# A two-layer decoder on eight cores: one pair of maxima per early step, and six tiles of the attention output quantised and projected ahead of the context

## The chip, the cores and the metric

The kernel is one program that runs on all 8 cores of one Trainium2 chip. Each core computes 128 of the 1024 output rows and repeats the first layer for all tokens (in an order that starts with its own batch). There is no traffic between cores. The time is device microseconds (us) of the slowest core.

## The reference, cut to what matters

x has 4 batches of 256 tokens of 256 features; `ctx_1024` is a second input with 128 features. Six blocks are added to x one after the other:

```python
x = x + attn0(layernorm(x))       # ternary weights, 8-bit activations per token, causal softmax, 16 heads of 16
x = x + scan0(ctx, layernorm(x))  # projection, convolution of 4 taps, softplus, 16 states per channel, gate silu(z)
x = x + ffn0(layernorm(x))        # ternary weights, squared relu with 8 bits
x = x + attn1(layernorm(x))       # own rows
x = x + cross1(layernorm(x), ctx) # 16 heads of 128 against the context
x = x + moe1(layernorm(x))        # 32 experts, 8 taken
```

The change touches the first two. Their core:

```python
sx = 127 / clip(max(abs(o), -1), 1e-5)            # o: attention output, one scale per token
out = (clip(round(o * sx), -128, 127) / sx) @ ternary(w_o).T
dt = softplus(dt_low @ w + b)                     # relu(v) + log(1 + exp(-abs(v)))
state = state * exp(dt * A) + (dt * u) * B        # per channel, state and token
y = sum_n(state * C) + D * u
```

## The kernel before

**The preamble (0 to 66 us).** The convolution runs on TensorE (PE) while VectorE (DVE) normalises and quantises x. GpSimd (POOL) builds constants, among them `SEL` (line 490), a 128x4096 table that picks a row and spreads it over partitions. DVE then forms queries and keys (`queries_keys`), and `dt` in a row of operations (lines 1067 to 1084): T1 = (T2 + 1) - 1, the negated `A2`, two subtractions, two additions, two more with the logarithm, and DTU = dt * u. Meanwhile ScalarE (ACT) rounds queries and keys to their high parts (line 662) and POOL subtracts these to get the low parts (`low_parts`, line 515). SyncE (SP) writes both parts to DRAM (`parts_out`) and reads them back as stacks for pairs of heads (`stacks`), in the order of its queue: parts of batches 0 and 1, stacks 0 and 1, parts of batches 2 and 3, stacks 2 and 3.

**The loop of 32 steps (66 to 238 us).** The scan of 16 states goes in halves of the tokens. Step m has, on DVE, `scan(m)` (line 1103), `read_out(m)` (line 1111, times C into PROD), `maxima(n)` (lines 1092 and 1095) and in every second step `attention_out`. POOL adds PROD to Y (`sum_states`, line 540) and prepares the input of scan m + 2 (`scan_inputs`, line 530). ACT computes the decays of step m + 1 (`decay`, line 685) and the exponentials of the scores (lines 705, 707). PE computes for pair n the scores whose maxima are wanted (`scores`), and for pair s, several steps later, the transposed scores minus the maxima (`scores_t`) and the values. Pairs are 32 (8 pairs of heads in 4 batches). `scores(n)` writes banks 1 and 0 for every n, so it waits for `maxima(n - 1)`. Before the change the steps 0, 1 and 2 each hold two pairs of maxima, and step m from 3 on the pair m + 3. Pair s is handled in step s + 2 up to step 28; steps 29, 30 and 31 hold the pairs 27 and 28, 29 and 30, and 31 (`PAIRS_AT`). Every fourth pair is a turnover: the maxima of the next four pairs go through `max_parts(g, 0..2)` on ACT and `max_rows(g, 0..2)` on PE.

**After the loop (238 to 284 us).** DVE quantises all 8 tiles of the attention output (`quantise(ATT)`), PE computes `context(0)` once the weights `wkv` have landed (they take the place of queries and keys, so SP issues them behind the last `scores_t`), then transposes the quantised tiles (`transpose_xq`), projects them (`wo_mm`) and goes on with contexts 1 to 3. ACT copies contexts out (`context`), copies one half of the transposed tiles (line 783) between contexts 0 and 1, and evaluates the gates (`gates(0)` after context 1, `gates(1)` after context 2). Then follow the gated sum, the feed-forward and the second layer, which the change leaves alone.

Each engine runs its list in order, and all order between engines is by semaphores (`ev(name)`); there is no planner. The constants `MAXIMA_AT`, `PAIRS_AT`, `LEAD` and `OFF` set which pair is in which step. `own(...)` makes an engine wait for its own last result.

Of the kernel before, what the change touches and what calls it, by code (L numbers as in the profile page):

```python
# [21 lines left out]
P = 128  # L22
B, S, D = 4, 256, 256
T = B * S // P
KD = D // P
# [61 lines left out]
def decoder(nc, a, out, parts, rows_b):  # L87
    with ExitStack() as ctx:
# [221 lines left out]
        def _(sp):  # L310
# [17 lines left out]
            def split_out(b, n, tile, part):  # L328

                ts = slice(b * S, (b + 1) * S)  # L330
                if n == 0:
                    sp.dma_start(parts[0][b, :, :, :, part].rearrange("v j d k t -> (v j d) k t"), tile[:, :, ts]
                                 ).then_inc(ev("parts%d" % (b % 2)), 16)
                else:
                    for k in range(KD):
                        sp.dma_start(parts[1][b, :, :, part, :, k].rearrange("v j d t -> (v j) d t"), tile[:, k, ts]
                                     ).then_inc(ev("parts%d" % (b % 2)), 16)
# [36 lines left out]
            def parts_out(b):  # L374
# [5 lines left out]
                split_out(b, 0, QT, 1)  # L380
                if b % 2 == 0:
# [6 lines left out]
            parts_out(0)  # L388
            parts_out(1)
# [4 lines left out]
            parts_out(2)  # L394
            parts_out(3)
            b_row(2)
            sp.wait_ge(ev("parts0"), 16 * 12)
            sp.wait_ge(ev("parts1"), 16 * 12)
# [3 lines left out]
            stacks(3)  # L402
            for s in range(0, 2 * NS, 2):
# [38 lines left out]
        def _(pool):  # L442
# [26 lines left out]

            pool.wait_ge(load["inw"], whole["inw"])  # L470
# [15 lines left out]
            own(pool.tensor_tensor(comb[:], identf[:, 0:2 * NS], identf[:, 2 * NS:4 * NS], ALU.add))  # L486
            own(pool.tensor_tensor(comb[:], comb[:], identf[:, 4 * NS:6 * NS], ALU.add))
            own(pool.tensor_tensor(comb[:, 0:8], identf[:, PART:PART + 8], identf[:, PART + 8:PART + 16], ALU.add))
            own(pool.tensor_tensor(comb[:, 0:8], comb[:, 0:8], identf[:, PART + 16:PART + 24], ALU.add))
            pool.tensor_scalar(SEL[:], comb[:].unsqueeze(2).broadcast_to([P, 2 * NS, P]), 1.0, 1.0, ALU.mult, ALU.mult  # L490
                               ).then_inc(ev("sel"), 1)
# [53 lines left out]
            pool.tensor_tensor(DTU[:, 0, half], DT[:, 0, half], U[:, 0, half], ALU.mult).then_inc(ev("dt_ready"), 1)  # L545
            pool.wait_ge(ev("dt_ready"), 2)
            scan_inputs(0)
            scan_inputs(1)

            for k in range(KD):  # L550
                own(pool.tensor_scalar(Y[:, k, :], U[:, k, :], pch[:, k, TAPS + 1:TAPS + 2], 1.0, ALU.mult, ALU.mult))
            for m in range(2 * NS):
# [3 lines left out]
                if m == 0:  # L556
                    pool.wait_ge(ev("dbu"), 3)
                    pool.wait_ge(ev("parts0"), 16 * 12)
                    pool.wait_ge(ev("parts1"), 16 * 12)
                    own(pool.memset(QSR[2][64:, 0].bitcast(F32), 0.0))  # L560
                    own(pool.memset(QSR[3][64:, 0].bitcast(F32), 0.0))
                    own(pool.memset(QSR[2][0:64, 1].bitcast(F32), 0.0))
                    pool.memset(QSR[3][0:64, 1].bitcast(F32), 0.0).then_inc(ev("zero"), 1)
# [36 lines left out]
        def _(act):  # L600
# [4 lines left out]

            act.wait_ge(load["w0"], whole["w0"])
# [48 lines left out]
            act.activation(T2, T1, ACT.Exp, scale=-1.0).then_inc(ev("dt_exp"), 1)  # L655
            act.activation(A2[:], pch[:, :, TAPS + 3:], ACT.Exp).then_inc(ev("a_exp"), 1)
# [8 lines left out]
            high_parts(0)  # L665
            high_parts(1)
# [1299 lines left out]
```

## Time and profile before

| | |
|---|---|
| median of 3 runs | 438.79 us (438.11 to 438.82) |
| the profiled execution | 439.57 us |
| its span, core 2, the slowest | 437.9 us |
| busy: PE, DVE, ACT, POOL | 343.8, 307.0, 230.6, 220.2 us |
| first scan starts | 66.36 us |
| last attention output on DVE ends | 238.3 us |
| feed-forward starts on PE | 281.1 us |

The span runs from the first to the last instruction of the slowest core; 1.7 us of the execution's time lie around it. All starts below are in us from its beginning. Cores 0 to 3 have a median span of 436.0 us and cores 4 to 7 of 432.3 us. A busy share over the whole span says little here, since the preamble, the loop, the stretch after it and the second layer each have another limit.

### The profile page before, as it was taken

Reading aid. Unit: us, or ns where it says so; the run is one execution under the profiler, and the core shown is the slowest. Engines: PE = TensorE matmul, PEld = TensorE weight load, DVE = VectorE, ACT = ScalarE, POOL = GpSimd, SP = SyncE. Lnnn points to the kernel's source line nnn. Section 1 sums busy time; section 2 is a strip of 40 time slices with the busy share of each in tenths; the row PEclk is TensorE's granted clock in tenths of the full one; section 3 lists DMA queues with packets and bytes.
Section 4 is the critical chain, followed back from the end, with each engine's and each line's share of the span. In section 5 each row is a group of like instructions: output and inputs, shape, how many; then the busy total and the mean of one; then the engine's idle time right before and its main releaser. Section 6 shows DMA issues by size and latency. Waiting matters only on the chain. (4 is left out here: it accounts for less than half of the span.)

```text
span 437.9 us, 5705 instructions; the slowest of 8 cores (427.8 to 437.9 us)
## 1 busy us (share of the span) xinstructions
PE 343.8 (79%) x1959; PEld 228.1 (52%) x1959; DVE 307.0 (70%) x562; ACT 230.6 (53%) x484; POOL 220.2 (50%) x170
## 2 busy tenths in 40 slices
PE   5998713797778878778675577889688998999997
PEld 2443312455445445445342234568467877896665
DVE  1989988589998989999936476799964213734322
ACT  2557912256665656575542167899544434662221
POOL 7560969959999898999943001057500000000000
PEclk9789955579997989899869596999998979899999
DMA  8903476323433434254004202200379322000000
GB/s 207 295 4 100 150 215 163 124 64 109 130 110 91 113 92 133 80 125 127 9 1 103 88 1 88 105 1 1 135 276 310 145 90 103 1 0 0 2 0 12
DMA packets 16270, 42.74 MB, mean 98 GB/s; under 512 B 2505, under 2 KB 7634, under 8 KB 14962
## 3 DMA queue, kind: packets, MB, share of 16 engines
q1 hardware_dynamic: 16242, 42.39, 31.6%
q8 instruction: 15, 0.25, 0.2%
q14 instruction: 13, 0.11, 0.1%
HBM read 37.99 MB, written 4.39 MB: 97 GB/s over the span
## 5 line engine op out<-in xcount | busy, mean ns | idle before, releaser
L540 POOL TENSOR_TENSOR Y<-Y,PROD 128x1024 f32<-128x1024 f32 x32 | 75.5, 2360 | 20.5 <-DVE PROD L1111 20.4
L1103 DVE TENSOR_TENSOR_SCAN DA<-decays,scan_mem 128x1024 f32<-128x1024 f32 x32 | 73.0, 2280 | 5.4 <-issue 3.0
L530 POOL TENSOR_TENSOR scan_mem<-DTU,QTC 128x1024 f32<-128x1024 f32 x32 | 75.6, 2364 | 1.2 <-DVE DTU L1084 1.2
L569 POOL TENSOR_TENSOR ny<-nv,halves_down 128x4 f32<-128x4 f32 (+1 forms) x8 | 7.2, 900 | 119.0 <-DVE nv L971 118.9
L685 ACT ACTIVATE decays<-UD,A 128x510 f32<-128x510 f32 x64 | 41.4, 678 | 35.8 <-DVE DA L1103 29.9
L1349 PE MATMUL bank<-PRT,ATTN 128*17 128x256 f32 (+1 forms) x256 | 28.4, 342 | 23.6 <-ACT PRT L707 13.3
L1349 PE MATMUL bank<-KST,QST 128*128 128x128 f32 (+1 forms) x128 | 30.8, 356 | 18.6 <-DVE MX L1095 12.8
L1111 DVE TENSOR_TENSOR PROD<-DA,bank 128x1024 f32<-128x1024 f32 x32 | 39.1, 1221 | 2.9
L1349 PEld LDWEIGHTS bank<-KST,QST 128*128 128x128 f32 x128 | 23.8, 231 | 26.8 <-DVE MX L1095 13.4
L1349 PEld LDWEIGHTS bank<-PRT,ATTN 128*17 128x17 f32 x256 | 12.0, 98 | 39.4 <-ACT PRT L707 33.6
L1349 PE MATMUL bank<-QST,KST 128*128 128x512 f32 x64 | 29.5, 461 | 0.0
L1092 DVE TENSOR_REDUCE MX<-bank 128x2 f32<-128x512 f32 x32 | 21.9, 685 | 7.5 <-PE bank L1349 7.5
L705 ACT ACTIVATE PRT<-bank 128x512 f32<-128x512 f32 x32 | 18.8, 588 | 11.1 <-PE bank L1349 10.6
L1349 PE MATMUL bank<-MR,SEL 128*128 128x128 bf16 (+1 forms) x128 | 22.7, 262 | 0.0
L697 ACT ACTIVATE MR<-bank 24x256 bf16<-24x256 f32 x24 | 9.0, 374 | 25.6 <-PE bank L1349 25.6
L1349 PE MATMUL bank<-BC,SEL 128*128 128x512 bf16 x32 | 13.3, 416 | 10.3 <-DVE PROD L1111 8.9
L1349 PE MATMUL bank<-causal,identb 128*128 128x256 bf16 x64 | 21.0, 328 | 0.0
L1349 PE MATMUL bank<-identf,MXR 128*24 128x128 f32 x96 | 18.8, 331 | 2.2 <-ACT MR L697 1.7
L1349 PE MATMUL bank<-identb,causal 128*128 128x256 bf16 x64 | 19.4, 302 | 0.0
L962 DVE BATCH_NORM_STATS2 stats<-X 128x6 f32<-128x256 f32 x32 | 11.1, 413 | 9.3 <-DMA X<-x_dram 9.1
L1349 PE MATMUL bank<-CFR,XN 128*128 128x512 f32 x64 | 16.4, 401 | 1.5 <-DVE XN L1178 1.5
L1338 DVE TENSOR_TENSOR PRT<-QTC,bank 128x384 f32<-128x384 f32 x8 | 4.4, 554 | 18.8 <-ACT QTC L925 18.8
(346 smaller groups left out, 866.2 us busy)
## 6 DMA issues: line engine op xcount, KB each, us to landing
QTC<-rows_b SPq DMA_DIRECT2D x16, 512.0 KB, 5.0
QST<-q_parts SPq DMA_DIRECT2D x64, 64.0 KB, 1.9
KST<-k_parts SPq DMA_DIRECT2D x16, 256.0 KB, 3.2
WEA<-we_dram SPq DMA_DIRECT2D x4, 768.0 KB, 8.9
QK<-wkv_dram SPq DMA_DIRECT2D x1, 2048.0 KB, 10.6
WQ<-wq_dram SPq DMA_DIRECT2D x1, 2048.0 KB, 8.2
UD<-wo_dram SPq DMA_DIRECT2D x1, 2048.0 KB, 8.9
X<-x_dram SPq DMA_DIRECT2D x1, 1024.0 KB, 7.4
```

Of the source, the lines that this page charges most:

```text
L530: pool.tensor_tensor(DBU[:, half].rearrange("p (k n) -> p k n", k=KD), DTU[:, :, cs], BROW[:, i % 2, cs].unsqueeze(1).broadcast_to([P, KD, ...
L540: pool.tensor_tensor(ys, ys, PROD[:, m % 2].rearrange("p (k b) l -> p k (b l)", k=KD), ALU.add).then_inc(ev("y_acc"), 1)
L569: pool.tensor_tensor(ny[:, t0:t0 + tiles], nv[:, t0:t0 + tiles], halves_down[:, 0:tiles], ALU.pow).then_inc(ev("root"), 1)
L685: ins = act.activation(DAP[:, 2 * k:2 * k + 2, 1:], DT[:, k, half * 512:half * 512 + 512].rearrange("p (b l) -> p b l", b=2)[:, :, 1:], AC ...
L697: act.activation(MR[PART:PART + 6 * GP, g % 2, :], bank[O_BANK][PART:PART + 6 * GP, 0:S], ACT.Copy).then_inc(ev("mr"), 1)
L705: act.activation(PX[:, s % 2, 0:2 * S], bank[KT0_BANK][:], ACT.Exp).then_inc(ev("exp0"), 1)
L962: ins = dve.bn_stats(stats[:, t, :], X[:, t, :])
L1092: dve.tensor_reduce(MX[:, g % 2, 1, 2 * u:2 * u + 2], bank[1][:].rearrange("p (j k) -> p j k", j=2), AX.X, ALU.max, negate=True)
L1103: dve.tensor_tensor_scan(ST.rearrange("p g l -> p (g l)"), decays[:], DBU[:, m % 2], 0.0, ALU.mult, ALU.add).then_inc(ev("scan"), 1)
L1111: dve.tensor_tensor(PROD[:, m % 2].rearrange("p (k b) l -> p k b l", k=KD), ST.rearrange("p (k b) l -> p k b l", k=KD), bank[C_BANK][:].re ...
L1338: own(dve.tensor_tensor(HE[:, g % 2, :], SG[:, g % 2, :], bank[3 + 2 * (g % 2)][:, 0:GW], ALU.mult))
L1349: return pe.matmul(o, l, r, start=start, stop=stop)
```

## The change

It does these things:

1. `SEL` is made by an ACT copy ahead of ACT's first absolute values; POOL's small sums for it move ahead of its taps.
2. The steps of `dt`: T1 = T2 + 1 and the negation of `A2` go to ACT; DVE uses `scalar_tensor_tensor` for (T1 - 1) - T2 and subtracts this from relu. DTU is computed in halves, so that `scan_inputs(0)` waits for the first half of the tokens only (`dt_first`).
3. D * u (`Y`) goes from POOL to ACT; the four memsets of the stacks 2 and 3 come ahead of POOL's loop.
4. SP writes queries of batches 0 and 1 and keys of batch 0, reads stacks 0 and 1, writes the other queries, then the other keys; stacks 2 and 3 no longer wait for all parts, and the keys of all batches are awaited ahead of SP's loop and at ACT's first `max_parts`.
5. Pairs 0 and 1 get scores and maxima ahead of the loop, pair 1 in banks 3 and 2, so that it does not wait for pair 0. Then pairs 2, 3 and 4 are in steps 0, 1 and 2, pairs 5 and 6 in step 3, 7 in step 4, as before from step 4 on.
6. In a turnover, ACT does `max_parts(g, 0)`, the decays, `max_parts(g, 1)`, the exponentials, `max_parts(g, 2)`. The parts of the ternary weights of steps 20 and 24 go to 26 and 27.
7. The attention outputs 13 and 14 move behind the scans of steps 30 and 31. DVE computes the levels of six tiles (`EARLY`) in step 29, ACT scales and rounds them in step 30, DVE makes them integers after step 31; the other two (`LAST`) are quantised after the last pair.
8. PE transposes the six tiles, projects them, transposes and projects the last two (banks 2 and 3), and only then computes context 0; ACT copies the transposed tiles out ahead of context 0.

```diff
+MAXIMA_AT = [[2], [3], [4], [5, 6], [7]] + [[m + LEAD - OFF] if m + LEAD - OFF < NPAIR else [] for m in range(5, 2 * NS)]
+EARLY, LAST = range(6), range(6, 8)
+SCORE_BANKS = ((1, 0), (KT1_BANK, KT0_BANK))
...
-            parts_out(0)
-            parts_out(1)
+            queries_out(0)
+            keys_out(0)
+            queries_out(1)
             sp.wait_ge(ev("parts0"), 16 * 6)
             sp.wait_ge(ev("zero"), 1)
             stacks(0)
             stacks(1)
-            parts_out(2)
-            parts_out(3)
+            queries_out(2)
+            queries_out(3)
+            for b in range(1, B):
+                keys_out(b)
...
+            act.wait_ge(ev("sel"), 1)
+            act.activation(SEL[:], comb[:].unsqueeze(2).broadcast_to([P, 2 * NS, P]), ACT.Copy).then_inc(ev("sel"), 1)
...
             high_parts(0)
+            act.wait_ge(ev("pre_exp"), 1)
+            act.activation(T1, T2, ACT.Identity, bias=onesf[:, 0:1]).then_inc(ev("rounded"), 1)
             high_parts(1)
...
             decay(0)
+            for k in range(KD):
+                ins = act.activation(Y[:, k, :], U[:, k, :], ACT.Copy, scale=pch[:, k, TAPS + 1:TAPS + 2])
...
                     if turnover:
                         max_parts(g, 0)
-                        max_parts(g, 1)
...
                     if turnover:
-                        max_parts(g, 2)
+                        max_parts(g, 1)
                     if s >= 0:
                         for kt in range(2):
                             exponentials(s, kt)
+                    if turnover:
+                        max_parts(g, 2)
+                if m == 30:
+                    act.wait_ge(ev("scales"), 3)
+                    for t in EARLY:
+                        act.activation(ATT[:, t, :], ATT[:, t, :], ACT.Identity, scale=sx[:, t:t + 1],
+                                       bias=magic[:, 0:1]).then_inc(ev("rounded"), 1)
...
+            for n in range(2):
+                maxima(n)
             for m in range(2 * NS):
                 scan(m)
+                if m >= 30:
+                    attention_out(m - 17)
                 read_out(m)
+                if m == 29:
+                    dve.wait_ge(ev("on0"), 12)
+                    levels(ATT, EARLY).then_inc(ev("scales"), 1)
...
-            pe.wait_ge(load["wkv"], whole["wkv"])
-            context(0)
+            pe.wait_ge(ev("mx"), NPAIR)
+            transpose_xq(T, EARLY, 0)
             pe.wait_ge(ev("exp0"), 2 * NPAIR)
-            keep_clock(5, 2)
-            transpose_xq(T)
             keep_clock(4, 2)
             pe.wait_ge(ev("xqt"), 4)
+            pe.wait_ge(ev("on0"), NPAIR // 2)
+            pe.wait_ge(ev("cm"), CREDIT + 32)
             for i in range(4):
+                if i == 3:
+                    transpose_xq(T, LAST, 2)
+                    pe.wait_ge(ev("xqt"), 6)
...
+            pe.wait_ge(load["wkv"], whole["wkv"])
+            context(0)
             for u in range(1, 4):
                 context(u)
```

## Rows read from the trace of the kernel before

**Rows 1.** Two stretches: length, busy us of PE, PEld, DVE, ACT, POOL, clock, DMA, GB/s
```profile
66.00:99.00 33.00, 21.55 (x103) 13.51 (x103) 25.44 (x29) 11.32 (x22) 26.77 (x17) 0.59 0.41 117
...
246.00:270.00 24.00, 18.75 (x75) 10.46 (x76) 12.72 (x38) 15.66 (x50) 2.05 (x2) 0.78 0.00 1
```

**Rows 2.** Timeline of the preamble: start, us, engine, line, what [idle before <- releaser]
```profile
13.17 3.60 POOL L490 TENSOR_SCALAR SEL<-comb 128x4096 bf16<-128x4096 f32 x1
13.18 3.60 DVE L951 TENSOR_TENSOR nt<-ny 128x8 f32<-128x8 f32 x1
19.90 8.67 PE L1349 MATMUL decays<-CTXP,DA 128*128 128x512 f32 x16
32.00 0.69 DVE L1002 COPY XNT<-bank 128x1024 bf16<-128x1024 bf16 x1 [1.27 <-PE bank L1390]
14.75 0.63 ACT L608 ACTIVATE UD<-QK 128x512 f32<-128x512 f32 x1 [5.75 <-DMA QK<-w_dram]
```

**Rows 3.** Timeline: the operations of dt on DVE, and the exponential on ACT
```profile
46.61 2.11 DVE L1067 TENSOR_SCALAR DA<-PROD 128x2048 f32<-128x2048 f32 x1
48.64 1.25 DVE L1069 TENSOR_SCALAR A<-A 128x32 f32<-128x32 f32 x1
49.81 3.42 DVE L1072 TENSOR_TENSOR DA<-PROD,DA 128x1024 f32<-128x1024 f32 x2
53.27 4.37 DVE L1076 TENSOR_TENSOR UD<-UD,DA 128x1024 f32<-128x1024 f32 x2
57.67 3.30 DVE L1080 TENSOR_TENSOR UD<-UD,Y 128x1024 f32<-128x1024 f32 x2
41.26 1.91 ACT L655 ACTIVATE PROD<-DA 128x2048 f32<-128x2048 f32 x1
```

**Rows 4.** Timeline of POOL from the low parts to D * u
```profile
43.90 2.51 POOL L515 TENSOR_TENSOR QK<-QK,XN 128x512 fp32r<-128x512 f32 x2 [10.09 <-ACT XN L662]
54.32 4.44 POOL L515 TENSOR_TENSOR QK<-QK,PRT 128x512 fp32r<-128x512 f32 x2
63.98 4.63 POOL L530 TENSOR_TENSOR scan_mem<-DTU,QTC 128x1024 f32<-128x1024 f32 x2 [1.16 <-DVE DTU L1084]
68.60 2.33 POOL L551 TENSOR_SCALAR Y<-UD,pch_xpw 128x1024 f32<-128x1024 f32 x2
```

**Rows 5.** Timeline: the first scores on PE and the first scan on DVE
```profile
60.12 0.80 PE L1349 MATMUL bank<-KST,QST 128*128 128x256 f32 x2 [5.81 <-DMA KST<-k_parts]
66.36 2.29 DVE L1103 TENSOR_TENSOR_SCAN DA<-decays,scan_mem 128x1024 f32<-128x1024 f32 x1 [2.45 <-POOL scan_mem L530]
```

**Rows 6.** Timeline of DVE: second maxima of step 0, first maxima of step 2
```profile
72.01 0.69 DVE L1092 TENSOR_REDUCE MX<-bank 128x2 f32<-128x512 f32 x1 [1.12 <-PE bank L1349]
85.76 0.69 DVE L1092 TENSOR_REDUCE MX<-bank 128x2 f32<-128x512 f32 x1 [2.64 <-PE bank L1349]
```

**Rows 7.** The steady loop: scans 5 and 28, scans by line, one turnover on ACT
```profile
98.96 2.28 DVE L1103 TENSOR_TENSOR_SCAN DA<-decays,scan_mem 128x1024 f32<-128x1024 f32 x1
210.11 2.28 DVE L1103 TENSOR_TENSOR_SCAN DA<-decays,scan_mem 128x1024 f32<-128x1024 f32 x1
L1103 DVE TENSOR_TENSOR_SCAN DA<-decays,scan_mem 128x1024 f32<-128x1024 f32 x23 | 52.4, 2280 | 3.0 <-issue 3.0
140.40 0.38 ACT L697 ACTIVATE MR<-bank 24x256 bf16<-24x256 f32 x1 [2.29 <-PE bank L1349]
```

**Rows 8.** Timeline of DVE: the attention output of step 29
```profile
225.20 0.21 DVE L1122 RECIPROCAL rden<-bank 128x8 f32<-128x8 f32 x1 [6.62 <-PE bank L1519]
```

**Rows 9.** The chain of waits behind the loop: start, us, what
```profile
235.41 10.59 DMA QK<-wkv_dram
...
246.04 3.80 PE decays L1349 x4
...
252.35 1.03 ACT XNT L783
...
253.43 3.65 PE bank L1349 x20
```

More of the change, by code:

```diff
@@ L545, in _ @@
             pool.tensor_tensor(DTU[:, 0, half], DT[:, 0, half], U[:, 0, half], ALU.mult).then_inc(ev("dt_ready"), 1)
+            pool.wait_ge(ev("dt_first"), 1)
+            scan_inputs(0)
             pool.wait_ge(ev("dt_ready"), 2)
-            scan_inputs(0)
             scan_inputs(1)
-            for k in range(KD):
-                own(pool.tensor_scalar(Y[:, k, :], U[:, k, :], pch[:, k, TAPS + 1:TAPS + 2], 1.0, ALU.mult, ALU.mult))
+            pool.wait_ge(ev("dbu"), 2)
+            pool.wait_ge(ev("q_parts"), 16 * 6)
+            own(pool.memset(QSR[2][64:, 0].bitcast(F32), 0.0))
+            own(pool.memset(QSR[3][64:, 0].bitcast(F32), 0.0))
+            own(pool.memset(QSR[2][0:64, 1].bitcast(F32), 0.0))
+            pool.memset(QSR[3][0:64, 1].bitcast(F32), 0.0).then_inc(ev("zero"), 1)
+            pool.wait_ge(ev("zero"), 2)
+            pool.wait_ge(ev("y_init"), 1)
             for m in range(2 * NS):
@@ L780, in _ @@
             act.wait_ge(ev("o_mm"), NPAIR)
+            for k in range(KD):
+                act.wait_ge(ev("xq_t"), 3 + k)
+                act.activation(XQT[:, k, 0:6 * P], bank[k][:].bitcast(BF16)[:, 0:6 * P], ACT.Copy
+                               ).then_inc(ev("xqt"), 1)
+            act.wait_ge(ev("xq_t"), 5)
+            act.activation(XQT[:, 0, 6 * P:], bank[2][:].bitcast(BF16)[:, 6 * P:], ACT.Copy).then_inc(ev("xqt"), 1)
             context(0)
-            act.wait_ge(ev("xq_t"), 3)
-            act.activation(XQT[:, 0, :], bank[0][:].bitcast(BF16), ACT.Copy).then_inc(ev("xqt"), 1)
             def gates(half):
@@ L1014, in _ @@
             dve.wait_ge(ev("ln0"), T)
-            quantise(XN)
+            quantise(XN, range(T))
             dve.wait_ge(load["own"], whole["own"])
@@ L1083, in _ @@
             dve.tensor_tensor(DTU[:, 0, half], DT[:, 0, half], U[:, 0, half], ALU.mult)
-            dve.tensor_tensor(DTU[:, 1], DT[:, 1], U[:, 1], ALU.mult).then_inc(ev("dt_ready"), 1)
+            dve.tensor_tensor(DTU[:, 1, half], DT[:, 1, half], U[:, 1, half], ALU.mult).then_inc(ev("dt_first"), 1)
+            half = slice(TOK // 2, TOK)
+            dve.tensor_tensor(DTU[:, 1, half], DT[:, 1, half], U[:, 1, half], ALU.mult).then_inc(ev("dt_ready"), 1)
             def maxima(n):
@@ L1532, in _ @@
             pe.wait_ge(ev("v_out0"), 4)
+            for n in range(2):
+                scores(n)
             for m in range(2 * NS):
@@ L1546, in _ @@
                     if first_of_slot:
-                        for n in (range(2 * m, 2 * m + 2) if m < 3 else (m + LEAD - OFF,)):
-                            if n < NPAIR:
-                                scores(n)
+                        for n in MAXIMA_AT[m]:
+                            scores(n)
                     first_of_slot = False
```

133 lines of the change are left out of this document (66 added, 67 removed).

## The prediction

> **What bounds the kernel now.** I read the chain of waits first, then one engine at a time in each stretch that the change touches. In the preamble the chain is PE until 32 us and DVE after that. DVE's copy at 32.00 waits 1.27 us for PE [rows 2], and PE has had no gap since the context landed at 10.87. From 32 to 61 us DVE has no gap, but its two-operand steps are slow: the six additions and subtractions on 1024 columns take 3.42 + 4.37 + 3.30 us, 1.85 us each [rows 3], while POOL's pairs of low parts on 512 columns go from 2.51 us to 4.44 us [rows 4]. Each slows the other. The first scan waits 2.45 us for its input [rows 5]. In steps 0 to 4 (66 to 99 us) nothing is full: DVE is busy 25.4 of 33 us and PE's clock is 0.59, mostly its lower level [rows 1]. There the second maxima of a step wait 1.12 us for scores that could only start behind the first, and step 2 waits 2.64 us for the first turnover [rows 6]. Steps 5 to 28 are bounded by DVE, with POOL hardly freer: 23 steps take 111.15 us, of which 3.0 us are waits of scans for decays [rows 7]. In step 29 DVE stands 6.62 us for the attention output before it may scan [rows 8]. Behind the loop the chain is the 10.59 us load of `wkv`, context 0, and then ACT, which is held by copy and projection between contexts 0 and 1 [rows 9]. The second layer is untouched.
>
> **SEL, 0 us.** The table costs POOL 3.60 us, and DVE's little product of 8 columns beside it takes the same 3.60 us instead of the 0.17 us of its neighbours [rows 2]: DVE stands still for it. Taking it away frees 3.4 us of DVE, yet DVE's scales wait for a mean that PE computes at 19.76 us behind the convolution, and PE reaches the transposes only after 8.67 us more of convolution [rows 2]. So at most 0.5 us appear, and these end in DVE's wait at 32.00. On ACT 4096 columns cost 3.8 us (twice the 1.91 us for 2048 [rows 3]) in a gap of 5.75 us [rows 2], shortened by 0.7 us because POOL's sums now precede the taps. 1.2 us of cover are left; if it were gone, each us would delay the absolute values and with them the mean. I take 0, bounds 0 to a loss of 1.
> The Trainium skill ("SBUF — State Buffer", "SBUF: two separate sides") says that VectorE and GpSimd take one pair of ports in turn and whole instructions block. The 3.60 us beside 3.60 us agree. By that rule the dt steps and the low parts form one queue, and freeing DVE of an operation shortens it only by what that operation held.
>
> **The dt steps, a gain of 1.9 us at the first scan.** DVE loses the 2.11 us step and the 1.25 us one [rows 3], 3.4 us in sum, but now waits for ACT: A2's two small operations, high parts of the first half (about 2.2 us), then T2 + 1 in 1.91 us, end at 47.7 instead of DVE's own start at 46.6. That leaves 2.3 us as the upper end. The lower end is 0: the 1.25 us is a 32-column operation that stood behind POOL, and POOL's eight low parts (1.25 us each alone, 2.2 us against DVE [rows 4]) are still there. Between them: 14.4 us from 46.6 to 61.0, less 1.4 us for the removed step alone and about 0.4 us for the low parts that POOL can finish while DVE waits, gives 12.6 us, so dt is complete at 60.2, a gain of 0.8. Then `scan_inputs(0)` needed the full DTU and came 3.0 us later; now two half operations and POOL's own half make 1.9 us. Gain 1.9, first scan input complete at 64.4. The rest hides: ACT's other high parts, logarithms and values end near 56, decays need dt. SP saves six of its writes ahead of stack 0 (53 instead of 54.93), so pairs 0 and 1 have scores by 62 and maxima by 64.5, just as the scan can start; before, scores came 5.2 us after the stack's issue [rows 5]. First scan at 64.5, bounds 62.7 and 66.5.
>
> **Steps 0 to 4, a gain of 3.4 us.** Steps 0 and 1 took 6.59 us each. Without the second maxima (1.09 us) and the stall (1.12 us [rows 6]) a step is 4.44 us, as the odd steps of the loop are: 2 x 2.15 = 4.3 us. POOL no longer has D * u (2.33 us [rows 4]), now on an idle ACT, but must do four memsets (2.2 us) before its loop; its inputs for scan 2 are complete at 73.6 against 73.4 wanted: 0.2 lost. The maxima saved were not dropped: step 3 now has two, the second behind the first on the same banks. Step 2 keeps its 2.64 us stall, as the turnover's chain ACT, PE, ACT is the same, and step 3 waits about 0.8 us for values and 1.1 us for the second scores. Steps 2 to 4 took 19.43 us and I get about 20.1. Sum 4.3 - 0.2 - 0.7 = 3.4 us. SP's keys (12 issues of 0.65 us) end near 70, stack 2 lands near 75 and is wanted near 79. Scan 5 starts at 93.7 instead of 98.96, 5.3 us earlier.
>
> **Steps 5 to 28, a gain of 2.5 us.** Scans, read-outs, maxima and outputs without a gap make 4.44 and 4.88 us in turn, 107.4 us for 23 steps against 111.15 [rows 7], so at most 3.7 us are to be had. The waits of scans come where PE is late in a turnover and ACT stands 2.29 us at `max_parts(g, 1)` with the decays behind it [rows 7]. The new order puts the decays first. Part returns as a wait of the read-out for `c_rows`, which stands behind `max_rows(g, 2)`. POOL needs 4.66 us per step itself, so nothing beyond is possible. Bounds 0 and 3.7.
>
> **Steps 29 to 31, a gain of 1.3 us.** Here and behind the loop I give times as if step 29 began at 214.99 as before. DVE need not stand 6.62 us [rows 8]: levels of six tiles (1.7 + 0.8 us) and scan 30 fit in it. But the end is set by the attention pairs on PE and ACT. Exponentials ahead of `max_parts(7, 2)` bring pair 27 0.9 us forward, and a scan 30 that is early lets the decays of step 31 stand no longer ahead of pair 29, 0.4 us more. ACT's six scalings (6 x 0.38 us) fall between pairs 30 and 31 and take 0.6 us from the last pair, though not from `scores_t(31)`, behind which SP issues `wkv`: its landing goes from 246.0 to 244.7. Bounds 0 and 2.5.
>
> **Behind the loop, a gain of 5.8 us more.** Six tiles' transposes start at 237, their projection ends near 240.7, the last two tiles at 242.2: all before `wkv` lands, where before quantising alone ran to 245.6. Context 0 follows at 244.7. It took 3.80 us at the lower clock [rows 9] and takes 1.9 us at the upper, as contexts 1 to 3 do. PE now stands only 2.5 us before it, where in this trace the clock fell 2 to 3 us after the last matmul; I take 2.8 us, 1.0 gained. Between contexts 0 and 1 ACT loses the copy of 1.03 us [rows 9] and the 3.73 us in which it stood for the 20 matmuls of 3.65 us [rows 9]: 4.75 us. Layer statistics for the gates are ready at 246.8 and 251.7 and wanted at 252 and 258, so contexts, gates and the rest keep their lengths. 1.0 + 4.8 = 5.8 us. Bounds 4.5 and 6.8.
>
> **Sum.** 1.9 + 3.4 + 2.5 + 1.3 + 5.8 = 14.9 us off the profiled execution's 439.57, so 424.7; that execution stood 0.8 us above the median of the runs, so 424.0 is what I give.
>
> **Rivals.**
> - *The early steps give nothing back (0.2).* The first scan stays near 66 because POOL's low parts and SP's queue bind as before, and step 3 pays for steps 0 and 1: at PE's lower clock one pair of scores is 1.6 us, values 1.5 us. For it: clock 0.59 [rows 1]. Against: 2.2 us per step leave by count. Early gain 1 to 2 instead of 5.3, the time 428.
> - *The loop is paced by POOL and ACT, no gain there, and the last steps none (0.14).* POOL's two operations are 4.66 us, equal to DVE's mean. Then 2.5 + 1.3 go: 428. Together with the one above 431.
> - *More is gained (0.2).* The low parts do not bind (1.5 more), the loop loses all its stalls (1.2), context 0 runs at the upper clock (0.9): 420.5.
> - *Slower (0.03).* `MR` of the next four pairs comes later than it did: `max_parts(g, 1)` behind the decays and `max_parts(g, 2)` behind the exponentials hold `values(s)` and the next scores in each of 7 turnovers. To cancel 14.9 us each must cost over 2.1 us; 2.3 us give 440. In the trace decays end about when PE has `max_rows(g, 1)` ready, so I see 0 to 0.5.
> - *The change does not do what it says (0.03).* The six tiles are not projected before the context, if ACT's scaling in step 30 delays them past 244.7: behind the loop only 1 us is gained, 429. They have 4 us of slack.
>
> **How the numbers follow.** 0.4 for the forecast within 422 to 426, the rest as above. The unknown ends added singly give 419.5 to 430; that I take as the range. A measurement of this kernel tells about 0.2% (0.9 us) from no change. Only the slower rival and half as much of unknown causes are at or above 438.
>
> **What would show it.** Right: DVE's 8-column product at 0.17 us and its copy still at 32; dt complete near 60 and first scan near 64.5; scan 2 at 73.7, scan 5 near 94; fewer waits of scans ahead of decays; projections before the load lands near 237 (in the new time), and no ACT wait between contexts 0 and 1. Wrong: first scan at 66, a stall over 1.5 us in step 3, `c_rows` late in each turnover, or gates that wait for the statistics.

## The result, and the profile after

The changed kernel takes **422.83 us** (median of 4 runs, 422.62 to 424.11) against 438.81 us for the kernel before (438.11 to 441.09), a ratio of 0.963 with a 95% interval of 0.959 to 0.967. The forecast was 424.0 us with a range of 419.5 to 430. The total came out near the forecast although its terms did not: one stage went the other way, and two others gave more than I had given them. In some executions the cores of one die or of both show a lower granted clock and take longer, so whole kernels are compared further down by the longer span of two neighbouring cores that both have a mean granted clock of at least 0.895, called a pair.

The page of after, its slowest core 3; the rows behind this one are of that core unless a sentence names another:

```profile
span 420.9 us, 5706 instructions; the slowest of 8 cores (414.3 to 420.9 us)
PE 339.0 (81%) x1954; PEld 225.7 (54%) x1954; DVE 303.1 (72%) x560; ACT 243.3 (58%) x497; POOL 214.2 (51%) x167
```

Against 343.8, 307.0, 230.6 and 220.2 us before, no engine lost more than 6 us of work. The 17.0 us of span are therefore waits and order, and must be looked for stage by stage. I call step m the stretch from scan m to scan m + 1. The table sets marks on DVE beside each other: medians over the eight cores, then the profiled slowest cores (2 before, 3 after).

| stage, us | before | after | change | slowest cores |
|---|---|---|---|---|
| first scan starts | 64.62 | 62.86 | -1.8 | 66.36 to 63.70: -2.7 |
| scan 0 to scan 5 | 32.17 | 27.82 | -4.4 | 32.60 to 30.10: -2.5 |
| scan 5 to scan 28 | 111.37 | 106.97 | -4.4 | 111.15 to 106.93: -4.2 |
| scan 29 to last attention output | 22.88 | 24.89 | +2.0 | 23.05 to 25.99: +2.9 |
| last attention output to last gate | 26.63 | 18.88 | -7.8 | 29.26 to 18.87: -10.4 |

The last column adds up to 16.8 of the 17.0 us. The rest of the program keeps its length. The medians hide a spread: before, the stretch from scan 5 to scan 28 took 107.24 to 114.43 us on the eight cores, and after, 106.93 to 108.23 us.

**Preamble.** Timeline (start, us, engine, line, what, [idle before <- releaser]), answering to [rows 2, 3, 5]:

```profile
13.28 0.17 DVE L976 TENSOR_TENSOR nt<-ny 128x8 f32<-128x8 f32 x1
9.96 3.61 ACT L614 ACTIVATE SEL<-comb 128x4096 bf16<-128x4096 f32 x1
45.99 3.63 DVE L1102 SCALAR_TENSOR_TENSOR DA<-DA,PROD 128x1024 f32<-128x1024 f32 x2 [0.87 <-ACT DA L678]
49.66 4.39 DVE L1106 TENSOR_TENSOR UD<-UD,DA 128x1024 f32<-128x1024 f32 x2
54.09 4.37 DVE L1110 TENSOR_TENSOR UD<-UD,Y 128x1024 f32<-128x1024 f32 x2
63.70 2.29 DVE L1136 TENSOR_TENSOR_SCAN DA<-decays,scan_mem 128x1024 f32<-128x1024 f32 x1 [0.38 <-POOL scan_mem L538]
```

The 8-column product is back at 0.17 us. `dt` still costs 12.4 us of DVE in three pairs (11.1 us before, and 3.4 us more for the two small steps that are gone): the last pair went from 3.30 to 4.37 us, because POOL's low parts run beside most of it, until 57.4 us (before, until 58.8 beside a pair that began at 57.67). The scan's wait for its input fell from 2.45 to 0.38 us.

**Early steps and loop.** PE's wait for stack 2 in step 2, then windows (length, busy us of PE, PEld, DVE, ACT, POOL, clock, DMA share, GB/s) for scan 0 to 5 and 5 to 28, then the scans of the loop grouped by line, answering to [rows 1, 7]:

```profile
79.88 0.80 PE L1391 MATMUL bank<-KST,QST 128*128 128x256 f32 x2 [1.60 <-DMA KST<-k_parts]
63.70:93.80 30.10, 18.86 (x97) 11.24 (x96) 23.45 (x24) 11.28 (x22) 24.10 (x14) 0.66 0.52 143
93.80:200.73 106.93, 84.33 (x635) 54.67 (x635) 104.46 (x115) 69.50 (x143) 106.72 (x47) 0.95 0.36 112
L1136 DVE TENSOR_TENSOR_SCAN DA<-decays,scan_mem 128x1024 f32<-128x1024 f32 x24 | 54.7, 2278 | 0.0
```

Steps 0 and 1 together take 9.35 us where they took 13.19 (medians, and within 0.03 us in every core). No scan waits in the loop, where 3.0 us of waits stood before. POOL is busy 106.72 of 106.93 us and DVE 104.46: the loop is now at the pace of these two, and as long as their work stays the same another order of PE and ACT has next to nothing left to win there.

**Last steps.** Timeline of steps 29 to 31, and three windows, answering to [rows 8]:

```profile
205.62 2.28 DVE L1136 TENSOR_TENSOR_SCAN DA<-decays,scan_mem 128x1024 f32<-128x1024 f32 x1
209.12 1.75 DVE L1014 TENSOR_REDUCE am<-XN 128x6 f32<-128x1536 f32 x1
210.90 0.76 DVE L1015 TENSOR_SCALAR am<-am 128x6 f32<-128x6 f32 x1
211.92 2.05 DVE L1017 TENSOR_SCALAR sx<-sx 128x6 f32<-128x6 f32 x1
214.12 2.29 DVE L1136 TENSOR_TENSOR_SCAN DA<-decays,scan_mem 128x1024 f32<-128x1024 f32 x1
216.54 0.29 DVE L1156 TENSOR_TENSOR XN<-bank,rden 128x128 f32<-128x128 f32 x1
216.98 1.48 PE L1391 MATMUL bank<-PRT,ATTN 128*17 128x256 f32 x8 [1.94 <-DVE XN L1156]
225.72 3.05 ACT L779 ACTIVATE XN<-XN,magic,sx 128x256 f32<-128x256 f32 x6
229.56 0.84 PE L1391 MATMUL bank<-PRT,ATTN 128*17 128x256 f32 x8 [1.63 <-ACT PRT L719]
212.00:213.00 1.00, 0.72 (x3) 0.49 (x3) 1.00 (x1) 0.23 (x1) 1.00 (x1) 0.73 0.02 8
213.00:214.00 1.00, 1.00 (x6) 0.71 (x6) 0.97 (x1) 0.02 (x1) 0.95 (x1) 0.50 0.00 0
212.00:226.00 14.00, 10.76 (x48) 5.72 (x50) 8.81 (x10) 5.03 (x11) 4.31 (x2) 0.52 0.01 2
```

A step of 6 columns takes 2.05 us (the same step on two tiles later takes 0.17). The levels fill 209.12 to 214.12, scan 30 follows, and attention output 13, now behind that scan, comes at 216.54 while PE waits 1.94 us for it. So it is in all eight cores: the levels take 5.0 us, output 13 starts 10.9 us after scan 29, although PE has its input ready 7.1 to 8.0 us after that scan, and PE waits 1.9 to 3.3 us for it.

PE's granted clock from 212 to 226 us is 0.52, nearly all at the lower of its two levels. It fell in the microsecond from 212, and PE's wait began only at 215.0, so in this core the wait is not what brought it down. Core 3 is also the extreme: in the same stretch of the other seven cores the clock is 0.64 to 0.88. In those seven it falls 2 to 4.5 us after the wait begins. Which part of the 2.0 us is the wait and which the clock, no row separates.

**Behind the loop.** Timeline of SP and PE, answering to [rows 9], and the length of the load in the profiled core before and after, then in core 1 before (queue, KB, us from issue to landing):

```profile
227.97 0.35 SPq L315 DMA_DIRECT2D QK<-wkv_dram  x1
231.17 0.83 PE L1432 MATMUL bank<-identb,XNT 128*128 128x128 bf16 x12
233.33 1.48 PE L1391 MATMUL bank<-W0T,XNT 128*128 128x256 bf16 x12 [0.47 <-ACT XNT L804]
235.50 0.61 PE L1391 MATMUL bank<-W0T,XNT 128*128 128x256 bf16 x4 [0.46 <-DVE XNT L1036]
235.94 1.88 PE L1391 MATMUL decays<-QK,CTXP 128*128 128x512 f32 x4
237.66 1.88 PE L1391 MATMUL bank<-QK,CTXP 128*128 128x512 f32 x4
QK<-wkv_dram SPq DMA_DIRECT2D x1, 2048.0 KB, 10.6
QK<-wkv_dram SPq DMA_DIRECT2D x1, 2048.0 KB, 7.6
QK<-wkv_dram SPq DMA_DIRECT2D x1, 2048.0 KB, 7.4
```

Context 0 takes 1.88 us instead of 3.80 and context 1 follows it at once. The load of `wkv` took 7.6 us from issue to landing and landed at 235.57 beside the last projection: PE waits for it on one core only, by 0.17 us. That it took 10.59 us before belongs to core 2 and not to that kernel: the other seven cores had 7.4 to 9.1 us, the eight cores after have 7.5 to 8.4, and the kernels of the experiments have cores at 10 us again. So about 2.6 us of the 10.4 in the last column above are this one slow load (10.59 against the median of 8.0), and the medians, 7.8 us, are the better measure.

### The profile page after: what moved, and what is told of

It is laid out like the page before. It is cut to its first block, busy times and chain, and to the rows that moved or that the text cites. A ratio compares the mean times of both kernels' runs of the same rounds, so it can differ in the third digit from the quotient of the medians.

```text
span 420.9 us, 5706 instructions; the slowest of 8 cores (414.3 to 420.9 us)
## 1 busy us (share of the span) xinstructions
PE 339.0 (81%) x1954; PEld 225.7 (54%) x1954; DVE 303.1 (72%) x560; ACT 243.3 (58%) x497; POOL 214.2 (51%) x167
## 4 chain that ended last, share of the span: by engine, by line
PE 28%; DVE 11%; ACT 9%; issue 2%; POOL 1%; ACTq 0%; DVEq 0%
PE bank L1391 20%; PE decays L1391 4%; ACT sqj L796 2%; DVE rm L1245 2%; PE decays L1760 1%; ACT ATTN L790 1%; PE bank L1719 1%; DVE UD L1250 1%; ACT PROD L815 1%; ACT XN L779 1%; PE bank L1850 1%; ACT XN L828 1%; PE decays L1921 1%; DVE XN L1220 1%; DVE DA L1136 1%
## 5 line engine op out<-in xcount | busy, mean ns | idle before, releaser
L548 POOL TENSOR_TENSOR Y<-Y,PROD 128x1024 f32<-128x1024 f32 x32 | 75.5, 2361 | 16.8 <-DVE PROD L1144 16.7
L1391 PE MATMUL bank<-KST,QST 128*128 128x128 f32 (+1 forms) x128 | 29.1, 342 | 12.7 <-DMA KST<-k_parts 10.0
L1391 PEld LDWEIGHTS bank<-KST,QST 128*128 128x128 f32 x128 | 22.6, 220 | 20.7 <-issue 16.6
L1391 PE MATMUL bank<-identf,MXR 128*24 128x128 f32 x96 | 17.4, 312 | 4.1 <-ACT MR L709 2.8
L987 DVE BATCH_NORM_STATS2 stats<-X 128x6 f32<-128x256 f32 x32 | 11.1, 414 | 9.4 <-DMA X<-x_dram 9.2
L950 ACT ACTIVATE QTC<-bank 128x384 f32<-128x384 f32 x8 | 3.9, 490 | 21.4 <-PE bank L1391 21.4
```

The source lines that it names most:

```text
L548: pool.tensor_tensor(ys, ys, PROD[:, m % 2].rearrange("p (k b) l -> p k (b l)", k=KD), ALU.add).then_inc(ev("y_acc"), 1)
L987: ins = dve.bn_stats(stats[:, t, :], X[:, t, :])
L1391: return pe.matmul(o, l, r, start=start, stop=stop)
```

## The experiments

I compare the marks above, as medians over eight cores of one profiled execution with the range, and name a whole time where it is telling. The second measure is the median over the pairs: 419.6 us for the kernel after (16 pairs). The experiments ran on three chips, none of them with enough pairs of the kernel after itself, so I take nothing from a difference of pairs under 1 us. All kernels below are the kernel after with one edit, unless said.

**The kernel after again.**

> The changed kernel itself once more, beside the others of this call, as their base. Both theories: 422 to 424.5 us, 14.5 to 17 us under the kernel before. If TensorE's clock between 6 and 16 us stays at its upper level on all cores, as in its first trace (the kernel before fell to 0.7 on cores 2, 3, 5 and 6 there), the 1.9 us by which its preamble was early repeat; if that was chance, some cores fall here too.

Measured: lowest time 422.4 us; scan 0 to 5 took 27.83 us (27.64 to 30.48), the loop 107.24, steps 29 on 24.25 (22.98 to 26.01), the part behind 19.03. TensorE's granted clock from 6 to 16 us, which the expectation leaves open, is 1.00 on seven of the eight cores and 0.66 on one, where the kernel before had 0.83 on five. These are the spreads against which the others are read.

**The order within a turnover as before.**

```diff
                     if turnover:
                         max_parts(g, 0)
+                        max_parts(g, 1)
...
                     if turnover:
-                        max_parts(g, 1)
+                        max_parts(g, 2)
...
-                    if turnover:
-                        max_parts(g, 2)
```

> Part 6 undone: at a turnover ACT does max_parts 0 and 1 ahead of the decays and max_parts 2 ahead of the exponentials, as before. Theory (the order took the waits for decays away): 3 to 4.5 us slower than the changed kernel, steps 5 to 28 take 110 to 111.5 us instead of 106.9, the scans wait some 3 us. Rival (the waits went because the clock stays at its upper level in this run, or because ACT's other work moved): 0 to 1 us slower.

Measured: the 23 steps take 112.75 us (108.34 to 113.71) against 107.24 on the same chip; the other stages move by less than 1 us. The pairs have 423.3 us (5 pairs) against 419.6. The scans wait again, in core 0 (scans of the loop, grouped by line):

```profile
L1135 DVE TENSOR_TENSOR_SCAN DA<-decays,scan_mem 128x1024 f32<-128x1024 f32 x23 | 52.5, 2281 | 3.7 <-issue 3.7
```

So ACT's order alone carries the loop's gain of 4.4 us: undoing it costs 5.5. In core 0 the scans wait 3.7 us and the maxima another 2.3 us for PE; in the kernel after neither waits.

**SEL on POOL, whole, and SEL on POOL with its four sums left early.**

```diff
-            act.wait_ge(ev("sel"), 1)
-            act.activation(SEL[:], comb[:].unsqueeze(2).broadcast_to([P, 2 * NS, P]), ACT.Copy).then_inc(ev("sel"), 1)
...
+            pool.tensor_scalar(SEL[:], comb[:].unsqueeze(2).broadcast_to([P, 2 * NS, P]), 1.0, 1.0, ALU.mult, ALU.mult
+                               ).then_inc(ev("sel"), 2)
```

> Part 1 undone: SEL and its four sums on POOL behind the memsets, as before. Theory of the prediction (DVE waits for the mean anyway): 0 to 0.5 us slower than the changed kernel, and DVE's copy near 30.1 stays. Rival (the four sums ahead of the taps delay PE's last tap work by 0.5 us, PE then stands less than 1.9 us ahead of the convolution, and its clock does not fall): the clock falls to 0.7 between 12 and 16 us on some cores, their copy comes at 32, and the time is 1.5 to 2 us longer.

> The kernel after with SEL built on GpSimd again, but with its four sums still ahead of the taps. Theory (VectorE is held by the write on GpSimd, 3.6 us in the trace before): VectorE's copy of the normalised input stays near 30 us on cores with TensorE at its upper clock, as with SEL on GpSimd whole; time 1 to 2 us above after. Rival (TensorE waits late taps and its clock falls for that): the copy comes at 28 to 29 us on those cores, time as after.

Measured: with SEL on POOL DVE's copy never starts before 29.78 us (median 30.31), with the sums early never before 29.99 (30.80); with SEL on ACT it comes from 27.80 on in the one chip (29.86) and from 28.02 on in the other (30.52). Counted over all kernels here, the copy starts before 29.5 us in 39 of the 88 cores with SEL on ACT and in none of the 24 with SEL on POOL. The timeline of core 7 with the early sums, and then core 0 of the kernel after:

```profile
12.69 3.63 POOL L500 TENSOR_SCALAR SEL<-comb 128x4096 bf16<-128x4096 f32 x1
12.89 3.45 DVE L976 SCALAR_TENSOR_TENSOR nt<-nt,nv 128x8 f32<-128x8 f32 x1
19.96 0.15 DVE L1045 TENSOR_SCALAR swi<-bank 128x4 f32<-128x4 f32 x1
29.99 0.67 DVE L1035 COPY XNT<-bank 128x1024 bf16<-128x1024 bf16 x1
```

```profile
18.03 0.16 DVE L1046 TENSOR_SCALAR swi<-bank 128x4 f32<-128x4 f32 x1 [1.41 <-PE bank L1391]
28.06 0.67 DVE L1036 COPY XNT<-bank 128x1024 bf16<-128x1024 bf16 x1
```

With SEL on POOL the scales wait for nothing: DVE itself is late, by the 3.4 us for which it stood. With SEL on ACT they wait for PE. So the block of DVE is what counts and not the place of the sums. On a core with a granted clock of 1.00 from 10 to 28 us (core 0 of the kernel after) the copy gains 1.9 us and the first scan 1.7 (earliest 62.39 and 62.60 against 60.70 and 60.95); on the others (0.81 in core 2 before, 0.90 in core 3 after) PE ends later anyway, and the medians of the first scan (63.23 with SEL on POOL, 63.72 without) show nothing. No difference in the whole time is shown: 418.9 us over 17 pairs against 419.6. The Trainium skill ("SBUF — State Buffer", "SBUF: two separate sides") says that GpSimd and VectorE share a pair of ports that one of them holds at a time; by that rule 3.63 us on POOL beside 3.45 on DVE is one instruction waiting out the other, and the traces agree.

**The maxima's schedule as before.**

```diff
-MAXIMA_AT = [[2], [3], [4], [5, 6], [7]] + [[m + LEAD - OFF] if m + LEAD - OFF < NPAIR else [] for m in range(5, 2 * NS)]
+MAXIMA_AT = [[0, 1], [2, 3], [4, 5], [6], [7]] + [[m + LEAD - OFF] if m + LEAD - OFF < NPAIR else [] for m in range(5, 2 * NS)]
...
-SCORE_BANKS = ((1, 0), (KT1_BANK, KT0_BANK))
+SCORE_BANKS = ((1, 0), (1, 0))
...
-            for n in range(2):
-                maxima(n)
...
-            for n in range(2):
-                scores(n)
```

> Part 5 undone: no scores ahead of the loop, two pairs of maxima in each of steps 0, 1 and 2, all in banks 1 and 0. Theory (each stall and each moved reduction counts, but the first turnover and step 3 give some back): scan 2 comes 4.0 to 4.5 us later after scan 0 than in the changed kernel, scan 5 3 to 4.5 us later, the time 3 to 4.5 us longer. Rival (stack 2 lands at 79.8 us and sets the end of step 2 in any case): only 1 to 2 us longer.

Measured: scan 0 to 5 takes 32.18 us (31.82 to 32.62), as before the change (32.17), against 27.83. Steps 0 and 1 take 13.19 us again, and steps 2 to 4 18.99 instead of 18.48. The first scan comes at 64.58 us (63.72 in the kernel after on the same chip, within its spread of 60.70 to 64.68), and the loop keeps its 107.24. The one change of schedule is the whole of that stage, 4.3 us. Timeline of core 2: the old wait of the second maxima [rows 6] is back.

```profile
70.19 0.69 DVE L1125 TENSOR_REDUCE MX<-bank 128x2 f32<-128x512 f32 x1 [1.13 <-PE bank L1389]
83.95 0.69 DVE L1125 TENSOR_REDUCE MX<-bank 128x2 f32<-128x512 f32 x1 [2.64 <-PE bank L1389]
```

**The two small steps of dt on DVE again.**

```diff
+            dve.tensor_scalar(T1, T2, 1.0, 1.0, ALU.add, ALU.subtract).then_inc(ev("rounded"), 1)
+            dve.tensor_scalar(A2[:], A2[:], -1.0, None, ALU.mult).then_inc(ev("pre_exp"), 1)
...
-                ins = dve.scalar_tensor_tensor(T1[:, k], T1[:, k], 1.0, T2[:, k], ALU.subtract, ALU.subtract)
+                ins = dve.tensor_tensor(T1[:, k], T1[:, k], T2[:, k], ALU.subtract)
```

> Half of part 2 undone: DVE computes T1 = (T2 + 1) - 1 and negates A2 itself, ACT does not. Theory (one port for DVE's two-operand steps and POOL's low parts, so little is freed): first scan 0.3 to 1.3 us later than in the changed kernel (63.7 us), and the time as much longer. Rival (operations taken off DVE count in full, less the wait for ACT): 2.3 us longer.

Measured: from the copy to the first scan 33.80 us (33.76 to 33.85) against 32.90 (32.66 to 32.93) in the next kernel, on the same chip with this part as in after: 0.9 us. In the whole time it is lost: lowest 420.62 us, and 418.8 over 10 pairs. The timeline of core 0 shows what the two steps cost:

```profile
45.70 1.22 DVE L1098 TENSOR_SCALAR DA<-PROD 128x2048 f32<-128x2048 f32 x1
46.83 1.28 DVE L1100 TENSOR_SCALAR A<-A 128x32 f32<-128x32 f32 x1
48.02 2.35 DVE L1103 TENSOR_TENSOR DA<-DA,PROD 128x1024 f32<-128x1024 f32 x2
```

Both together are 2.5 us here and the pair behind them 2.35 us, 4.9 in all. After, the pair alone is 3.49 us on core 0, where it need not wait, and 3.63 behind a wait of 0.87, 4.5 us, on core 3: between 1.4 and 0.4 us less. The other half of the change to `dt`, the product in halves, was not undone.

**Context 0 ahead of the projections, as before.**

```diff
             keep_clock(4, 2)
+            pe.wait_ge(load["wkv"], whole["wkv"])
+            context(0)
             pe.wait_ge(ev("xqt"), 4)
...
-            pe.wait_ge(load["wkv"], whole["wkv"])
-            context(0)
```

> Half of part 8 undone: PE waits for wkv and computes context 0 ahead of the projection of the six tiles, everything else as changed (ACT still copies the tiles out before context 0). Theory (the place of context 0 matters since projection and quantising of the last tiles then stand between contexts 0 and 1): gates end 2 to 4 us later, the time 2 to 4 us longer. Rival (the gain behind the loop comes from the early quantising alone): 0 to 1 us longer.

Measured: last attention output to last gate 22.90 us (19.90 to 25.88) against 18.88, and against 19.12 to 19.88 in the other kernels on the same chip; 422.6 over 12 pairs; lowest time 426.34. Timeline of core 5:

```profile
233.48 3.78 PE L1391 MATMUL decays<-QK,CTXP 128*128 128x512 f32 x4 [5.24 <-DMA QK<-wkv_dram]
240.55 1.88 PE L1391 MATMUL bank<-QK,CTXP 128*128 128x512 f32 x4
```

PE stands 5.24 us for the load, and context 0 then takes twice its time, 3.78 us at the lower clock. This core has a slow load (9.9 us); on the other seven PE stands 1.4 to 5.1 us for it, and context 0 takes 2.0 to 3.8. The order is worth 3 to 4 us of the 7.8. What remains is not taken apart: the early quantising of six tiles, which this kernel keeps, was not undone by itself, and the last attention output comes 3.6 us behind the load's issue instead of 2.6 (core 3 after, core 2 before), a microsecond that the last steps lost and this stage gets back.

**The levels of six tiles behind step 31 instead of step 29.**

```diff
+                if m == 31:
+                    dve.wait_ge(ev("on0"), 12)
+                    levels(ATT, EARLY).then_inc(ev("scales"), 1)
...
-                if m == 29:
-                    dve.wait_ge(ev("on0"), 12)
-                    levels(ATT, EARLY).then_inc(ev("scales"), 1)
```

> The levels of six tiles move on DVE from behind read-out 29 to behind scan 31. Theory (in the changed kernel they take 5.0 us instead of 2.5, because POOL holds the shared port, and with scan 30 they hold attention output 13 back, for which PE stands 1.94 us at the values of pair 28): scan 30 near 209.3 instead of 214.1, attention output 13 near 213.3 instead of 216.8, the time 1.5 to 3 us shorter. Rival (the last pairs are set by PE at its lower clock, and ACT's scaling then waits for the later levels): within 0.7 us.

Measured: scan 29 to 30 takes 3.72 us instead of 8.50, scan 29 to the last attention output 21.34 (20.59 to 23.58) instead of 24.49 and 24.84 in the two kernels above on the same chip. Of 12 pairs the median is **415.7 us** (414.7 to 417.8). The kernel above with dt on DVE has 418.8 there: 3.1 us more, of which at most the 0.9 us is its own. Timeline and windows of core 2:

```profile
204.66 2.29 DVE L1136 TENSOR_TENSOR_SCAN DA<-decays,scan_mem 128x1024 f32<-128x1024 f32 x1
210.19 0.29 DVE L1156 TENSOR_TENSOR XN<-bank,rden 128x128 f32<-128x128 f32 x1
214.88 1.73 DVE L1014 TENSOR_REDUCE am<-XN 128x6 f32<-128x1536 f32 x1
217.07 0.17 DVE L1017 TENSOR_SCALAR sx<-sx 128x6 f32<-128x6 f32 x1
201.00:211.00 10.00, 8.10 (x48) 4.62 (x49) 6.23 (x6) 4.18 (x9) 8.26 (x4) 0.66 0.00 1
211.00:225.00 14.00, 9.17 (x77) 5.32 (x77) 11.10 (x22) 9.35 (x20) 4.71 (x2) 1.00 0.29 97
```

The small step is back at 0.17 us. Attention output 13 starts 7.4 to 9.7 us behind scan 29, 0.2 us after PE has its input ready, instead of 10.9, and PE no longer waits for it. The granted clock of the last 14 us here is 1.00; over the eight cores it is 0.83 to 1.00 in that stretch, where the kernel after has 0.52 to 0.88. In the 10 us ahead of it the clock of this core is 0.66, so it too has a stretch at the lower level, only earlier.

**Stack 2 read earlier by SP, alone.**

```diff
-            for b in range(1, B):
+            for b in range(1, B - 1):
                 keys_out(b)
-            b_row(2)
...
             stacks(2)
+            keys_out(3)
+            b_row(2)
             stacks(3)
```

> SP reads stack 2 ahead of the keys of batch 3 and of row 2 of B. Theory (in the changed kernel stack 2 lands at 79.8 us, and PE stands 1.60 us for it in step 2): that wait goes, step 2 takes 7.3 instead of 8.85 us, the time is 1 to 1.6 us shorter. Rival (the keys of batch 3 land later, ACT's first max_parts waits for them, and nothing is won): within 0.5 us or longer.

Measured: step 2 (scan 2 to 3) takes 10.89 us (10.26 to 11.31) against 7.2: worse. ACT, core 4:

```profile
74.04 0.24 ACT L707 ACTIVATE MXR<-MX 128x48 f32<-128x48 f32 x1 [4.82 <-DMA k_parts<-QK]
```

ACT waits for all keys there, and the last keys are now written behind the stack.

**That wait moved, and then both.**

```diff
                     if s == 0:
-                        act.wait_ge(ev("parts0"), 16 * 6)
-                        act.wait_ge(ev("k_parts"), 16 * 12)
                         max_parts(0, 0)
...
                     if s >= 0:
+                        if s == 0:
+                            act.wait_ge(ev("parts0"), 16 * 6)
+                            act.wait_ge(ev("k_parts"), 16 * 12)
                         for kt in range(2):
                             exponentials(s, kt)
```

The second and third kernels also have the reduction of the levels behind scan 30, its small steps behind scan 31 and, on DVE behind step 31 and in place of ACT's scaling, the following (the third has the stack's edit above besides):

```diff
+            for t in EARLY:
+                ins = dve.tensor_scalar(ATT[:, t, :], ATT[:, t, :], sx[:, t:t + 1], MAGIC, ALU.mult, ALU.add)
```

> Only ScalarE's wait for stack 2's even half (k_parts) is moved: from ahead of the maxima's parts of step 0's row to ahead of the exponentials of row 0. Theory (the wait holds ScalarE's maxima, and with them everything behind; in the trace after, core 3, it ended 1.7 us of ScalarE's idle time): steps 2 to 3 take about 7.2 us on every core instead of 7.2 to 9.5, and the time is 0 to 1.5 us under the kernel after. Rival (TensorE's decays of batch 2 wait for the same load anyway, 1.60 us, landing at 79.8): steps 2 to 3 stay as spread as after, time unchanged within 0.5 us.

> The wait moved as in c1, the reduction of the levels behind scan 30 and its small operations behind scan 31, and the scaling of the six early tiles on VectorE behind the last read-out instead of on ScalarE (3.05 us there). Theory (the levels under the shared port cost step 30, and ScalarE's scaling costs the last projection): from the start of step 29's scan to the last attention output about 20.5 us instead of 23.0 to 26.0 after and 21.2 with the levels late alone; time 4 to 6 us under the kernel after. Rival (TensorE at its lower clock there sets the pace): 21 to 23 us, time 1 to 3 us under after.

> c2's kernel with SyncE's stack 2 read ahead of the keys of batch 3. With the stacks earlier alone steps 2 to 3 took 10.3 to 11.3 us, ScalarE waiting 5.2 us for k_parts. Theory (that wait stood at the wrong place on ScalarE): with the wait ahead of the exponentials the loss goes, steps 2 to 3 take at most 7.5 us, time equal to c2 within 1 us. Rival (the load itself is what is late, whoever waits): steps 2 to 3 stay at 10 us or more, time 3 us above c2.

Measured, step 2: with the wait moved alone 7.17 to 9.09 us, as spread as after; its rival holds. What waits on PE are the scores that read the stack, in core 7:

```profile
81.49 0.80 PE L1392 MATMUL bank<-KST,QST 128*128 128x256 f32 x2 [1.84 <-DMA KST<-k_parts]
```

With both edits step 2 takes **7.17 to 7.18 us in all eight cores**, and scan 0 to 5 27.73 (27.72 to 28.19). Either edit alone gives nothing or 3.7 us of loss. That fits two waits one behind the other, ACT's for the keys and PE's for the stack, but it is not shown: the kernel with SEL on POOL, which has neither edit, also took 7.17 to 7.18 us in all eight cores, while the other kernels with neither edit and the new schedule of maxima had two to eight cores above that.

Measured, steps 29 on, in the second kernel (wait, late levels, scaling on DVE): 21.93 us (20.56 to 23.49), in the third 21.33 (20.57 to 23.54). Late levels alone had 21.34 on another chip, so no gain from taking the scaling off ACT is shown. The timeline of core 2 of the second kernel shows where it went:

```profile
219.40 3.77 DVE L1184 TENSOR_SCALAR XN<-XN,sx 128x256 f32<-128x256 f32 x6
222.52 0.44 PE L1570 MATMUL bank<-identf,OT 128*128 128x128 f32 x2 [0.49 <-ACT OT L725]
223.20 1.30 DVE L1027 TENSOR_SCALAR XNT<-XN 128x256 bf16<-128x256 f32 x6
224.42 0.20 DVE L1159 RECIPROCAL rden<-bank 128x8 f32<-128x8 f32 x1
```

PE is done at 222.96, but the last attention output stands behind 5.1 us of quantising on DVE and starts at 224.65. One wait replaced another. The cores at 23.49 and 23.54 had a granted clock of 0.54 in the 10 us from the start of scan 29; the three of the second kernel at 20.56 had 1.00. The lowest whole times of the three kernels are 440.2, 438.2 and 438.8 us, and they have 3, 0 and 1 pairs, so none is shown to beat the kernel after. The best that is shown are the 415.7 us of the late levels; with the early steps of the third kernel they were not run.

## Why the prediction came out as it did

**Missed: steps 29 to 31.** I forecast a gain of 1.3 us; they lost 2.9 on the slowest cores and 2.0 in the medians. The step that failed is "DVE need not stand 6.62 us: levels of six tiles and scan 30 fit in it", and it failed twice. I priced the levels at 2.5 us, but they were 5.0: the first and the third of their four small steps took 0.76 and 2.05 us instead of 0.17, beside POOL's operations of 2.4 us each, the behaviour that [rows 2] had shown me at SEL. And the gap was no longer there to fill. Before, PE had the input of attention output 13 ready 10.2 us after scan 29 (7.2 to 10.5 over the cores); after, 7.1 to 8.0, where I had moved the pair by 0.9 us. That left 3.5 us behind the read-out, and levels and scan 30 took 7.3, so output 13 came at 10.9 and PE waited for it. How much of PE's being early is the new order and how much its clock was not separated. The late levels show the rest: with them the step takes 0.17 us, and the stage 21.34 us against 22.88 before the change, so the gain of 1.3 us that I had forecast is there once the levels are out of the gap.

A smaller term there: ACT's six scalings took 3.05 us in a row, and PE waits 1.63 us for the exponentials of the last pair. Where the scaling is on DVE instead (core 2 of the kernel shown last above) it waits 0.61, so about 1.0 us and not 0.6 was lost there.

**Mis-sized: SEL, 0 us.** On cores whose granted clock stays at 1.00 it is 1.9 us at the copy. I read that "PE reaches the transposes only after 8.67 us more of convolution" on core 2, where the granted clock was 0.81; there it was true. In core 0 of the kernel after, at 1.00, the same matmuls take 7.12 us. The gain reaches the first scan with at most 1.7 us, and the whole time with nothing that these runs can show.

**Mis-sized: dt, 1.9 us at the first scan.** The interval from copy to scan shrank by 1.1 us in the medians (34.00 to 32.91), 0.9 of it by the two small steps. The scan's wait fell from 2.45 to 0.38 us as foreseen, but with the last pair at 4.37 us instead of 3.30 half of this was lost again. Together with the copy the first scan came at 62.86, or 63.70 in the profiled core, where I had 64.5.

**Steps 0 to 4, 3.4 us.** The mechanism holds and is shown by undoing it: 4.3 us in the medians. Steps 0 and 1 gave 3.8 us where I had 4.1, and steps 2 to 4, which I had as losing 0.7, gave 0.5. The profiled core had only 2.5 in all, because stack 2 was late there: issued at 72.22 it landed at about 79.8, not "near 75", and step 2 took 8.85 us instead of 7.18.

**Steps 5 to 28, 2.5 us.** All of the 3.7 us that I named as the upper end came, and 0.5 more. The 0.5 was a slip in the sum: only 11 of the 23 steps hold an attention output, and 12 x 4.44 + 11 x 4.88 is 107.0 us, not 107.4. My deduction for a read-out late on `c_rows` was not called for. Undoing ACT's order shows the cause.

**Behind the loop, 5.8 us.** 7.8 in the medians and 10.4 on the slowest cores. The contexts follow one another without ACT's 4.75 us, as I had it. Context 0 gained 1.9 and not 1.0 us, since PE hardly stands before it now. The load's 10.59 us, from which I took the landing, was the slowest of eight cores (median 8.0 before and 7.7 after), and with it that core's stage was 2.6 us longer than the median one; why it differs from core to core is not shown. The projections end at 236.1 us and the load lands at 235.57: they are not "all before `wkv` lands", as I had it, but only 0.5 us behind it.

Of the rivals, the two that saw no gain in the early steps or in the loop are refuted by the stages; that the last steps give nothing, which the second one also held, came true, though not for its reason. "More is gained" named the loop's stalls and context 0 rightly, but its total did not come. That the forecast's total was near is partly luck. On the slowest cores the terms were off by +0.8 (first scan), -0.9 (steps 0 to 4), +1.7 (loop), -4.2 (last steps) and +4.6 us (behind the loop), and about 2.6 of the last are the one slow load of the core on which I had read.

## What to carry to other kernels

Price a small VectorE step at what stands beside it on GpSimd, not at its own length, wherever GpSimd is busy. An idle gap of an engine that is the next link of a chain is not free room: put only work in it that ends before the awaited operand comes, and ask first whether the same change lets that operand come sooner. Before reading a stage's bound on the slowest core, read it on other cores too: here the slowest had a lower granted clock in one stage and a slow load in another, and neither was the kernel's. Moving one of two waits alone gave nothing, the other a loss; a pair of edits that may depend on each other is worth a run together.

## What the runs showed that I had not expected

- Moving one ScalarE order in seven turnovers was worth 4 to 5 us: with it no scan of the loop waits.
- The same small VectorE step took 0.17 or 2.05 us, by what GpSimd did beside it.
- In steps 29 to 31 TensorE waited 1.9 to 3.3 us for one attention output and had a granted clock of 0.52 to 0.88 over 14 us; with the output on time it was 0.83 to 1.00. In the slowest core the clock fell 2.6 us before the wait began, in the seven others 2 to 4.5 us after. The same eight matmuls took 1.48 us at the one level and 0.84 us at the other.
- The same load of 2 MB took 7.4 to 10.6 us on the eight cores of one execution of the kernel before.
- The step that waits for the stack took 7.17 to 9.53 us over the cores of the kernel after, and 7.17 to 7.18 in all eight cores of two of the kernels here, one of them without any edit to its waits.
